# Group weights behind VectorE's side work, and heads, residual and queries moved, in a two-layer attention kernel

**Profile.** The page is one execution under the profiler, slowest core; times in us unless marked ns, Lnnn a source line. Parts: engine busy times, 40 slices in busy tenths (PEclk is TensorE's granted clock), DMA queues, the critical chain, the costliest instruction groups (busy, mean ns, idle before and its releaser), DMA issues.

```text
span 2269.9 us, 35106 instructions
## 1 busy us (share of the span) xinstructions
PE 2070.3 (91%) x11934; PEld 1314.9 (58%) x12025; DVE 1884.1 (83%) x3584; ACT 1666.5 (73%) x3271; POOL 390.5 (17%) x1160
## 2 busy tenths in 40 slices
PE   3788899989999999998999999998999999999975
PEld 1455566656666666665666666565666666666632
DVE  4888888888888888888888888888888888888733
ACT  3787887777777777778777787777777777777621
POOL 0000121121121122111122111111111111221221
PEclk9999999999999999999999999999999999999976
DMA  2798877776777777776687777776577777767700
GB/s 64 142 171 157 153 142 144 143 134 112 135 144 144 142 144 138 144 140 121 124 147 137 147 138 146 145 144 131 111 128 142 138 138 139 141 131 142 134 10 14
DMA packets 1083030, 297.43 MB, mean 131 GB/s; under 512 B 1068140, under 2 KB 1070540, under 8 KB 1082852
## 3 DMA queue, kind: packets, MB, share of 16 engines
q1 hardware_dynamic: 1080224, 293.94, 68.5%
q10 hardware_dynamic: 2628, 1.24, 0.2%
HBM read 18.28 MB, written 8.39 MB: 12 GB/s over the span
## 4 chain that ended last, share of the span: by engine, by line
PE 55%; DVE 20%; ACT 15%; issue 8%; POOL 1%; DMA 1%; SPq 0%; another core or an unknown queue 0%; DVEq 0%; ACTq 0%; POOLq 0%
PE psS L912 16%; DVE probs L658 9%; PE ps L1007 8%; ACT probs L419 6%; PE psO L930 6%; PE psO L932 6%; PE psO L931 6%; PE ps L970 4%; DVE split L668 3%; ACT split L430 3%; PE ps L960 2%; PE ps L1003 2%; ACT xt L445 2%; PE ps L985 1%; PE ps L948 1%
## 5 line engine op out<-in xcount | busy, mean ns | idle before, releaser
L419 ACT ACTIVATE probs<-psS,nb,sc 128x1024 f32<-128x1024 f32 x512 | 615.0, 1201 | 218.4 <-DVE probs L658 215.7
L668 DVE SCALAR_TENSOR_TENSOR split<-probs,weight,split 128x1024 f16<-128x1024 f32 x512 | 679.5, 1327 | 66.6 <-ACT split L430 65.2
L658 DVE TENSOR_SCALAR_CACHE_REDUCE probs<-psS,nsc 128x1024 bf16<-128x1024 f32 x512 | 654.8, 1279 | 58.8 <-PE psS L912 46.1
L430 ACT ACTIVATE split<-probs,weight 128x1024 f16<-128x1024 f32 x512 | 587.2, 1147 | 58.7 <-DVE weight L681 57.8
L930 PE MATMUL psO<-turned_p,vh 128*128 128x256 f16 x2048 | 569.6, 278 | 62.2 <-ACT zg L437 61.8
L932 PE MATMUL psO<-turned_p,vl 128*128 128x256 f16 x2048 | 570.8, 279 | 0.0
L931 PE MATMUL psO<-turned_p,vh 128*128 128x256 f16 x2048 | 570.4, 279 | 0.0
L912 PE MATMUL psS<-kh,qh 128*128 128x512 f16 x1024 | 309.1, 384 | 19.0 <-ACT probs L419 14.6
L912 PE MATMUL psS<-kh,ql 128*128 128x512 f16 x1024 | 305.4, 380 | 0.0
L912 PE MATMUL psS<-kl,qh 128*128 128x512 f16 x1024 | 305.3, 380 | 0.0
L930 PEld LDWEIGHTS psO<-turned_p,vh 128*128 128x128 f16 x2048 | 204.0, 100 | 157.2 <-ACT zg L437 75.6
(11 more groups left out here) (168 smaller groups left out, 2399.5 us busy)
## 6 DMA issues: line engine op xcount, KB each, us to landing
h<-x_in SPq DMA_DIRECT2D x32, 256.0 KB, 3.7
turned_p<-split SPq DMA_TRANSPOSE x512, 4.3
tt<-x_in SPq DMA_DIRECT2D x32, 256.0 KB, 3.6
out<-ob SPq DMA_DIRECT2D x32, 256.0 KB, 2.9
ew_s<-expert_w ACTq DMA_DIRECT2D x1, 512.0 KB
wkv_s<-l_wkvT ACTq DMA_DIRECT2D x1, 128.0 KB
bkv_s<-l_bkv_rows ACTq DMA_DIRECT2D x1, 128.0 KB
turned_p<-c_sel ACTq DMA_DIRECT2D x1, 96.0 KB
```

Source lines behind the costliest of these rows:

```text
L419: nc.scalar.activation(probs[:, k % RP, :], bank("scores", k), ACT.Exp, scale=sc[:, :], bias=nb[:, t % 2, g:g + 1], accum_out=rowsum[:, t ...
L430: nc.scalar.activation(split[:, k % RH, 0, :], probs[:, k % RP, :], ACT.Copy, scale=weight[:, t % 2, g:g + 1]).then_inc(high_split, 1)
L658: v.tensor_scalar(probs[:, k % RP, 0:KG // 2].bitcast(bf16), bank("scores", k), nsc[:, :], None, ALU.mult, ALU.min, accum_out=nb[:, t % 2, ...
L668: v.scalar_tensor_tensor(split[:, k % RH, 1, :], probs[:, k % RP, :], weight[:, t % 2, g:g + 1], split[:, k % RH, 0, :], ALU.mult, ALU.sub ...
```

**Old kernel.**

| | before |
|---|---|
| time, median of 3 runs | 2270.16 us (2268.43 to 2270.41) |
| time of the profiled execution | 2271.72 us |
| span of the profiled execution | 2269.9 us |
| TensorE (PE) busy | 2070.3 us, 91% |
| VectorE (DVE) busy | 1884.1 us, 83% |
| ScalarE (ACT) busy | 1666.5 us, 73% |
| GpSimd (POOL) busy | 390.5 us, 17% |
| granted TensorE clock, mean | 0.969 of full speed |
| chain of work that ended last | PE 55%, DVE 20%, ACT 15%, issue 8% |

**Computes.**

```python
def _L0_conv_ref(x, norm_w, norm_b, Wq, bq, Wk, bk, Wv, bv, Wo, bo):
    h = group_norm(x, norm_w, norm_b)            # as tokens: (B, N, C)
    ...
    scores = jnp.einsum('bnc,bmc->bnm', qf, kf) * C ** (-0.5)
    attn = jax.nn.softmax(scores, axis=-1)
    o = jnp.einsum('bnm,bmc->bnc', attn, vf)
    o = jnp.einsum('bnc,cd->bnd', o, Wo) + bo
    return x + o
...
x = _L0_conv_ref(x, ...)
t = _to_tokens(x)
t = t + _L1_attn_ref(_ln_t(t), ...)   # linear attention over a window of blocks of 256
t = t + _L1_ffn_ref(_ln_t(t), ...)    # 8 experts, the top 2 by a router
x = _from_tokens(t, x)
```

**Change tried.** On VectorE, `part_weights` and `query_low` now come at the end of a slot, behind the side work, and not ahead of it. The queries are projected one slot sooner (`QUERY_LEAD` 7). `copy_heads` moves from the start of slot 27 of a tile to the end of slot 26's layer 0 work on ScalarE, ahead of the side work of slot 26. The sums of the second layer norm, and the transposes that feed them, move from side step 14 to 15, so they now come behind the copy. The residual addition moves from VectorE to GpSimd. The heads are copied into the other half of `zg`, and the waits that guard that buffer follow.

```diff
-    KEY_LEAD, QUERY_LEAD = 2, 6
+    KEY_LEAD, QUERY_LEAD = 2, 7
...
-        osb = zg[:, 0, :]
+        osb = zg[:, 1, :]
...
-        QUERY_AT = {first_slot(n) - QUERY_LEAD: n for n in range(NALL)}
+        QUERY_AT = {max(0, first_slot(n) - QUERY_LEAD): n for n in range(NALL)}
...
+        HEADS_AT = {first_slot(n) + PV_START + 2 * UNIT - 1: n for n in range(NALL)}
...
         # GpSimd
+            def residual(m):
+                pool.wait_ge(heads_copied, m + 1)
+                pool.wait_ge(residual_loaded, 16 * (m + 1))
+                nc.gpsimd.tensor_tensor(tt[:, m % 2, :], osb, tt[:, m % 2, :], ALU.add).then_inc(layer0_out, 1)
...
             def side(n, j):
                 if has(n, 1):
+                    if j == 0:
+                        residual(n - 1)
...
         # ScalarE
             def copy_heads(n):
                 act.wait_ge(pv_done, 2 * UNIT * (n + 1))
                 if n >= 4:
-                    act.wait_ge(expert_done, E * (n - 4) + E - 1)
+                    act.wait_ge(expert_done, E * (n - 3))
...
-                    if j == 14:
+                    if j == 15:
                         ln_sums(1, n - 2)
...
             for slot in range(END):
-                if slot in SIDE_AT and SIDE_AT[slot][1] == 0 and has(SIDE_AT[slot][0], 1):
-                    copy_heads(SIDE_AT[slot][0] - 1)
                 if slot - DELAY in SCORE_AT:
                     split_high(*SCORE_AT[slot - DELAY])
...
                 if slot in QUERY_AT:
                     query_high(QUERY_AT[slot])
+                if slot in HEADS_AT:
+                    copy_heads(HEADS_AT[slot])
                 if slot in NORM_AT:
...
         # VectorE
-            def residual(m):
-                dve.wait_ge(heads_copied, m + 1)
-                dve.wait_ge(residual_loaded, 16 * (m + 1))
-                v.tensor_tensor(tt[:, m % 2, :], osb, tt[:, m % 2, :], ALU.add).then_inc(layer0_out, 1)
...
             def gate_input(m, e):
                 dve.wait_ge(gate_spread, E * m + e + 1)
-                if e == 0:
+                if e == 1:
                     dve.wait_ge(layer0_out, min(m + 4, NALL))
...
             def side(n, j):
-                if has(n, 1) and j == 0:
-                    residual(n - 1)
                 if has(n, 4):
...
                     split_low(*SCORE_AT[slot - DELAY])
-                if slot in SCORE_AT and SCORE_AT[slot][1] % NG == NG - 1:
-                    part_weights(*SCORE_AT[slot])
...
-                if slot in QUERY_AT:
-                    query_low(QUERY_AT[slot])
...
                 if slot in SIDE_AT:
                     side(*SIDE_AT[slot])
+                if slot in QUERY_AT:
+                    query_low(QUERY_AT[slot])
+                if slot in SCORE_AT and SCORE_AT[slot][1] % NG == NG - 1:
+                    part_weights(*SCORE_AT[slot])
...
         # TensorE
-                    if j == 14:
+                    if j == 15:
                         turn_tokens(1, n - 2, t1[:, n % 2, :], t1_ready)
```

**Forecast.** TensorE was taken as the bound, losing time at the seam between query tiles. Gains of 28 us (earlier copy) and 12 us (weights), less 2 us (queries), sum to 38 us: 2270 - 38 = 2232 us, range 2195 to 2260.

**After the run.** New time over old: 0.9767, so faster.

| | before | changed |
|---|---|---|
| time, median of 4 runs | 2270.28 us (2268.43 to 2270.55) | 2216.81 us (2214.13 to 2220.32) |
| ratio, with its 95% interval | | 0.9767 (0.975 to 0.9784) |
| span of the profiled execution | 2269.9 us | 2213.3 us |
| VectorE (DVE) busy | 1884.1 us | 1869.9 us |
| GpSimd (POOL) busy | 390.5 us | 430.3 us |

The change made the kernel 53.5 us faster (2270.28 - 2216.81). The forecast was 38 us.

A forecast was written before the change was run, and what follows sets the result against it.

The forecast's parts named there:

- TensorE is the bound, and the seam its loss: TensorE bounds the kernel; its one large repeated wait, between query tiles for ScalarE's copy, is 61.8 us in 28 waits.
- The copy 1.0 us earlier through the order of the sums: On ScalarE, second layer norm sums go behind the heads' copy, which ends about 1.0 us earlier in 28 tiles: 28 us.
- Not to add TensorE's wait for the tokens that it transposes: The transposes' 11.7 us wait for t goes too, but only lets TensorE reach the copy sooner; not added.
- The weights bring the copy 0.43 us earlier: On VectorE, side work fills the weights' wait shortly ahead of the copy: 0.43 us in 28 tiles, 12 us.
- the other three waits of a tile: VectorE's other weight waits for an exponential, of four per tile, save nothing by themselves, because TensorE sets the pace there.
- The earlier queries at 2 us: The queries' low half comes one slot sooner, ahead of the maximum the copy's exponential needs: 2 us taken off the gain.
- The clock: After the seam wait TensorE runs slow: a value product takes 0.42 us, 0.27 us some 4 us later; no term.
- The residual on GpSimd at no cost: The residual leaves VectorE for idle GpSimd, at no cost.
- The strongest other side, late weights: Weights wait behind side work, splits and transposes slip: new 1 us wait per tile, seam unchanged, 2302 us; slower 0.11.

**Why the prediction had the direction right and the sum too small.**

A tile of 512 queries has 16 slots; they are numbered here by the side work in them, so that slots 14 and 15 end one tile's value products and slot 0 begins the next. Of the 31 seams between tiles 21 are alike; they are called ordinary here.

The main cause, as measured: TensorE sets the pace, and what it lost, it lost at the seam between two query tiles, where it waits for ScalarE to copy the heads out of the accumulator and then often runs at 1.2 GHz for a while. Two pieces of the change made the gain. Putting the copy ahead of the second layer norm's sums, with the transposes for them one step later, took the kernel from 2271.0 to 2234.1 us by itself; putting the group weights behind VectorE's side work took it to 2253.5 us by itself; both together took it from 2269.5 to 2208.3 us. The earlier queries gave 14 us of that back: with their lead set back from 7 slots to 6 the changed kernel took 2202.5 us, not 2216.8.

- **TensorE is the bound, and the seam its loss: right.** Outside the four slots around the seam, the other twelve slots of an ordinary tile take 46.4 us before, after, and in every experiment. Over the whole trace slots 14, 15, 0 and 1 became 56.9 us shorter, all others 3.2 us longer.
- **The copy 1.0 us earlier through the order of the sums: right.** With that order alone it ended 1.03 us earlier in the tile (9.96 us after the start of slot 14, 10.99 before).
- **Not to add TensorE's wait for the tokens that it transposes: right.** In the changed kernel slots 14 and 15 are 0.75 us shorter, but the wait for the copy is only 0.17 us shorter (1.93 for 2.10 us); both together are the 0.93 us by which the copy comes earlier.
- **The weights bring the copy 0.43 us earlier: right, 0.50 us measured with only the weights moved.** That the other three waits of a tile save nothing was wrong for one of them. The weights made in slot 0 stood on VectorE ahead of the first gate product (the tokens times the gate of the first expert), which TensorE needs in slot 1. With the seam's order alone slot 1 took 5.34 us; with the weights moved as well, 4.55 us.
- **The earlier queries at 2 us: this term was mis-sized; it measured 14.3 us.** The prediction saw that the queries' low half comes to stand ahead of the maximum on which the copy depends, but it counted neither the 0.75 us of the operation nor the 0.74 us for which VectorE waits there. They do not add up on the copy, since ScalarE's work in front of it shrinks by the high half, but 0.6 us per tile is left.
- **The clock: the step that failed.** The prediction saw the slow products behind the wait and gave them no term. In the kernel before, a seam at which the clock fell had a slot 0 of up to 6.95 us, one at which it held 5.32 us. In the changed kernel the clock holds behind all 19 ordinary waits of 1.92 to 1.94 us and falls behind 2 of all 28 waits (22 before), and 29.4 us of the gain lie in the work behind the wait. With the clock held that work took 3.2 us in both kernels (5.32 - 2.11 and 5.13 - 1.93), so these 29.4 us are the slow products. That is no clean price of the clock: with the wait filled by unused products and nothing else changed the clock held at every seam, yet the kernel gained only 18.7 us (2252.4 for 2271.0), since TensorE then waited for the gate product instead. The low clock had hidden that wait: an ordinary tile in which the clock had fallen became 0.85 us shorter by holding it alone (64.95 to 64.10 us). With only the weights moved it became 0.49 us shorter where the clock fell and 2.17 us shorter where it held. The two were worth more removed together than one by one.
- **The residual on GpSimd at no cost: no loss against VectorE, but not free.** On GpSimd it overlaps with VectorE's split of the probabilities and holds it up. In 7 of the 21 ordinary tiles of the changed kernel the split is late enough for slot 1 to take 4.36 to 4.76 us and not 4.12, some 3 us in all. With seam order and weights alone (residual on VectorE, lead 6) the kernel took 2208.3 us, the changed kernel with a lead of 6 took 2202.5 us; the two differ in the residual, its buffer and the place of the queries' low half. The difference lies in slot 1 (143.0 and 136.5 us over the whole trace); which of the three makes it was not separated.
- **The strongest other side, late weights: they came late, and it cost nothing.** ScalarE's wait for them went from 57.8 to 139.0 us in all, but the halves that a DMA transposes for TensorE still lay ready: TensorE waited 0.3 us in all for that DMA, before and after.

The sum of 38 us was low by 15.5 us: the clock and the gate wait were missing from it, and the queries' loss, which works the other way, was too small in it. That the time came so near is in part luck. What the sum counted, the earlier copy, gave 23.2 us and not 38 (15.8 us in slots 14 and 15, 7.4 us of the wait); the rest of slots 0 and 1 gave another 33.7 us (29.4 and 4.3) for which it had no term, and the other twelve slots took 3.2 us back.

The Trainium skill, on its page "TensorE: Matmul & The Clock Gate", section "HAM oscillation — how this bites in real kernels", describes a loop in which the wait of each tile sends the clock down, so that every next tile starts slow and the price is paid once per tile. This trace agrees in kind: before the change, slow products stand behind 22 of the 28 waits for the copy, and 29 us of slot 0 went with them.

**What to carry to other kernels.**

Where one engine sets the pace, lay its slots before and after beside each other: here twelve of sixteen were equal, and the whole question shrank to four. A wait on that engine can cost more than its length, so price the clock behind it from the trace, by comparing a place where it fell with one where it held; and look for the wait that the slow stretch hides. A move to an idle engine can still hold up the busy one, so look at what the two do at the same time. When a piece of a change moves an operation, follow the chain from the operation that ends the wait back through the engines, and count both the moved operation and its own wait in every place where it now stands.

**What the runs showed of the hardware that was not expected.**

- The length of the wait does not decide alone whether the clock falls. Behind waits of 2.10 to 2.11 us, in the same place of a tile, it fell in 18 of 21 tiles before and in 10 of 21 in the trace with only the weights moved, which is of that kernel's fastest execution; its times also spread most, from 2244.7 to 2258.2 us. With the weights put back in the changed kernel the waits were 2.43 to 2.69 us, and it still held in 4 of 21. Behind 1.68 us (seam order alone) it fell in none of 21. With TensorE kept busy it never fell. What makes the difference behind waits of equal length is open.
- GpSimd's residual and VectorE's split (the low half of the probabilities) shut each other out. In the changed kernel 31 of the 32 residuals overlap with a split. In 28 of them the residual started first: it took 1.27 or 1.28 us, and the split always ended 1.08 us after it, however long the two overlapped (0.47 to 1.21 us). Such a split took 1.56 to 2.29 us, the others 1.28 us (median). In the other 3 the split started first and took 1.29 us, and the residual ended 1.12 or 1.13 us after it, the longest after 2.29 us. The Trainium skill, "SBUF — State Buffer", section "SBUF: two separate sides", has VectorE operations with two inputs in SBUF and GpSimd operations that read SBUF exclude each other for a whole instruction. The trace agrees: the end of the first sets the end of the second. The worst case in the changed kernel, up to TensorE's wait:

```profile
1751.15 1.27 POOL L309 TENSOR_TENSOR tt<-zg,tt 128x512 f32<-128x512 f32 x1 [0.70 <-DMA tt<-x_in]
1751.21 2.29 DVE L676 SCALAR_TENSOR_TENSOR split<-probs,weight,split 128x1024 f16<-128x1024 f32 x1 [1.29 <-ACT split L438]
...
1753.43 0.68 DVE L766 TENSOR_TENSOR zg<-ps,z 128x512 f32<-128x512 f32 x1
...
1754.16 0.39 PE L1004 MATMUL ps<-gT,sel 128*128 128x512 bf16 x1 [0.47 <-DVE zg L766]
```
